# FC2 of a Swin block as three float16 products, with gelu's output split on GpSimd

**Profile.** One profiled execution on the slowest core, in us unless ns is written; L12 is line 12 of the kernel. 1 busy time (PEld: TensorE's weight loads), 2 busy tenths in 40 slices (PEclk: granted clock), 3 DMA queues, 4 the chain that ended last, 5 costly groups with the idle time before them and its releaser, 6 DMA issues.

```text
span 2934.7 us, 141485 instructions
## 1 busy us (share of the span) xinstructions
PE 2835.0 (97%) x54820; PEld 2387.2 (81%) x54820; DVE 2404.5 (82%) x7142; ACT 2000.5 (68%) x3208; POOL 1758.0 (60%) x2088
## 2 busy tenths in 40 slices
PE   4999999999999999999999999999999999999997
PEld 2788888888878888888888888878888788888886
DVE  6888887888878888788888888878888788888885
ACT  2676776777767777667766776767777677677674
POOL 3566566566656666565665666656666556656655
PEclk9999999999999999999999999999999999999999
DMA  3444454445444554444444444445445444444441
GB/s 83 121 130 127 127 130 120 129 122 131 130 118 120 129 131 121 123 126 130 122 131 122 128 128 130 124 118 130 130 119 133 117 129 128 127 126 129 125 117 43
DMA packets 414934, 359.65 MB, mean 123 GB/s; under 512 B 63646, under 2 KB 414176, under 8 KB 414204
## 3 DMA queue, kind: packets, MB, share of 16 engines
q1 hardware_dynamic: 414220, 350.04, 45.8%
HBM read 193.29 MB, written 154.14 MB: 118 GB/s over the span
## 4 chain that ended last, share of the span: by engine, by line
PE 90%; ACT 5%; issue 2%; DVE 2%; POOL 0%; SPq 0%; DMA 0%; DVEq 0%; ACTq 0%; POOLq 0%
PE psum L512 19%; PE psum L494 11%; PE psum L420 8%; PE psum L476 8%; PE psum L538 7%; PE psum L553 6%; PE psum L601 6%; PE psum L632 6%; PE psum L633 6%; PE psum L430 5%; ACT probs L694 4%; PE psum L591 3%; PE psum L438 3%; PE psum L455 2%; PE psum L580 1%
## 5 line engine op out<-in xcount | busy, mean ns | idle before, releaser
L694 ACT ACTIVATE probs<-psum 113x784 f32<-113x784 f32 x768 | 632.3, 823 | 642.8 <-PE psum L494 639.7
L812 DVE TENSOR_REDUCE nmax<-psum 113x16 f32<-113x784 f32 x768 | 745.0, 970 | 148.0 <-PE psum L476 147.6
L383 POOL TENSOR_SCALAR ve<-mv 98x8 f32<-98x8 f32 (+1 forms) x264 | 63.6, 241 | 1082.3 <-DVE mv L841 1082.3
L512 PE MATMUL psum<-vbd,probs 128*49 128x18 f32 x24576 | 641.4, 198 | 4.1 <-issue 3.8
L512 PEld LDWEIGHTS psum<-vbd,probs 128*49 128x49 f32 x24576 | 631.5, 126 | 6.9 <-issue 6.2
L494 PE MATMUL psum<-qbd,kst 128*49 128x196 f16 x6144 | 401.6, 251 | 36.0 <-DVE xfl L847 25.8
L390 POOL TENSOR_TENSOR rs<-ve,half 98x8 f32<-98x8 f32 (+1 forms) x264 | 435.0, 1648 | 0.0
L395 POOL TENSOR_TENSOR xn<-xn,rs 98x768 f32<-98x768 f32 (+1 forms) x264 | 382.8, 1450 | 74.5 <-POOL rs L390 74.2
L836 DVE BATCH_NORM_STATS2 st<-tok 98x6 f32<-98x96 f32 x2080 | 359.4, 245 | 71.8 <-ACT tok L701 56.8
L476 PE MATMUL psum<-kbd,qst 128*49 128x196 f16 x6144 | 398.7, 250 | 5.7 <-DVE nmax L812 3.2
L386 POOL TENSOR_TENSOR xn<-tok,mv 98x768 f32<-98x768 f32 (+1 forms) x264 | 384.5, 1456 | 0.6 <-POOL ve L383 0.6
(11 more groups left out here) (90 smaller groups left out, 5638.2 us busy)
## 6 DMA issues: line engine op xcount, KB each, us to landing
stack_pages<-nat SPq DMA_DIRECT2D x256, 294.0 KB, 3.1
kst<-stack_pages SPq DMA_DIRECT2D x256, 220.5 KB
qbd<-stack_pages SPq DMA_DIRECT2D x1024, 55.1 KB
stack_pages<-nat SPq DMA_DIRECT2D x256, 147.0 KB, 2.1
xr<-in_x_dram SPq DMA_DIRECT2D x224, 147.0 KB, 2.5
out_dram<-yr SPq DMA_DIRECT2D x224, 147.0 KB, 2.1
qst<-stack_pages SPq DMA_DIRECT2D x256, 73.5 KB
kbd<-stack_pages SPq DMA_DIRECT2D x1024, 18.4 KB
```

Of the source, the lines that this page charges most:

```text
L512: last = nc.tensor.matmul(dst[:, :, h, :], probs[:, b.c % 2, h // 4, p, h % 4 * L:(h % 4 + 1) * L], vbd[:, b.c % 4, p * NH + h, :, :], sta ...
L694: nc.scalar.activation(probs[0:PR, b.c % 2, u, :, :].rearrange("j (g q) k -> j g (q k)", g=2), psum[0:PR, B:B + 2, 0:2 * CH], ACT.Exp).the ...
L812: nc.vector.tensor_reduce(dst, psum[0:PR, A:A + 2, 0:2 * CH].rearrange("i g (q h j) -> i g q h j", q=2, j=L), axis=AX.X, op=ALU.max, negat ...
```

**Timings so far.**

- median of 3 runs: 2933.02 us (2930.35 to 2939.53)
- the profiled execution: 2936.45 us, span 2934.7 us
- granted TensorE clock: 0.994
- chain that ended last: TensorE 90%, ScalarE 5%

**Task.**

```python
f = _ln(x.transpose(0, 2, 3, 1), g1, b1)
win = _window_partition(jnp.roll(f, (-SS, -SS), axis=(1, 2)))
q, k, v = (win @ w_qkv + b_qkv) split into 12 heads
attn = softmax(einsum('bhid,bhjd->bhij', q, k) * scale + mask)
out = einsum('bhij,bhjd->bihd', attn, v) @ w_proj + b_proj
f = x + roll(_window_reverse(out), (SS, SS)).transpose(0, 3, 1, 2)
m = _ln(f.transpose(0, 2, 3, 1), g2, b2)
m = gelu(m @ w_fc1 + b_fc1, approximate=False) @ w_fc2 + b_fc2
return f + m.transpose(0, 3, 1, 2)
```

**Patch.** FC2's weights are multiplied by 64 and split into a float16 high and low part once, at the start. GpSimd splits gelu's output into a float16 high and low part for each band, at the start of an even step, and no longer adds the bias. TensorE computes FC2 as three float16 products in place of each float32 one, 12 of 196 columns for a band. ScalarE multiplies the accumulators by 1/64 and adds the bias, reading and writing the same PSUM bank, and VectorE then adds f as before.

```diff
--- before.py
+++ after.py
@@ -62,7 +62,6 @@
 
 LOAD, ORDER, TURN, BACK, QK, KEYS, VALUES, SCORE, STACK, PROB, WEIGH = 9, 7, 6, 5, 4, 3, 2, 2, 2, 0, -1
 AFTER = 8
-BIAS = -4
 HIDDEN, RESULT, STORE = (-5, -4), (-6, -5), (-7, -6)
 N_CONST = 9 + 6
 
@@ -140,6 +139,8 @@
         oT = sb("oT", [FULL, TOK])
         f = sb("f", [C, 8, TOK])
         hid = sb("hid", [FULL, 2, 3, PART])
+        hidh, hidl = sb("hidh", [FULL, 2, 3, PART], F16), sb("hidl", [FULL, 2, 3, PART], F16)
+        w2h, w2l = sb("w2h", [FULL, 3, C], F16), sb("w2l", [FULL, 3, C], F16)
         yr = sb("yr", [C, 2, WS, SIDE])
 
         psum = ctx.enter_context(nc.psum_tensor("psum", [128, 8, 512], F32))
@@ -178,7 +179,8 @@
         p_made, exp_done = sem("p_made"), sem("exp_done")
         pv_made, o_inverted, o_normed = sem("pv_made"), sem("o_inverted"), sem("o_normed")
         ot_made, o_in, proj_made, f_made = sem("ot_made"), sem("o_in"), sem("proj_made"), sem("f_made")
-        f_biased = sem("f_biased")
+        w2_split = sem("w2_split")
+        hid_high, hid_low, w2_wide, y_scaled = sem("hid_high"), sem("hid_low"), sem("w2_wide"), sem("y_scaled")
         fc1_made, gelu_done, fc2_made, y_made = sem("fc1_made"), sem("gelu_done"), sem("fc2_made"), sem("y_made")
 
         block = ctx.enter_context(nc.Block())
@@ -367,13 +369,15 @@
                 nc.gpsimd.tensor_copy(end[:, :, 0:WS - SHIFT], src[:, :, SIDE - WS + SHIFT:SIDE])
                 nc.gpsimd.tensor_copy(end[:, :, WS - SHIFT:WS], src[:, :, 0:SHIFT]).then_inc(x_ordered, 1)
 
-            def add_bias(b):
-
-                if first(b, 0):
-                    pool.wait_ge(consts_in, 16 * N_CONST)
-                pool.wait_ge(t_made, b.step(AFTER).count(1, 1))
+            def split_hidden(b):
+                n = b.c % 2
+                pool.wait_ge(gelu_done, b.count(1, 1))
+                wait(pool, fc2_made, b.count(1, -1))
                 alone(pool)
-                nc.gpsimd.tensor_scalar(f[:, b.c % 8, :], f[:, b.c % 8, :], vec[:, BF:BF + 1], None, ALU.add).then_inc(f_biased, 1)
+                nc.gpsimd.tensor_copy(hidh[:, n, :, :], hid[:, n, :, :]).then_inc(hid_high, 1)
+                pool.wait_ge(hid_high, b.count(1, 1))
+                alone(pool)
+                nc.gpsimd.tensor_tensor(hidl[:, n, :, :], hid[:, n, :, :], hidh[:, n, :, :], ALU.subtract).then_inc(hid_low, 1)
 
             def normalise(b):
                 n, groups = b.c % 2, kinds(b) * PAIRS
@@ -397,14 +401,16 @@
 
             def step(t):
                 filling = t.i is None and t.c < 0
+                if not odd(t):
+                    for offset in RESULT:
+                        if has(t.step(offset)):
+                            split_hidden(t.step(offset))
                 if filling and has(t.step(ORDER)):
                     order_x(t.step(ORDER))
                 if turns(t.step(TURN)):
                     normalise(t.step(TURN))
                 if not filling and has(t.step(ORDER)):
                     order_x(t.step(ORDER))
-                if has(t.step(BIAS)):
-                    add_bias(t.step(BIAS))
 
             steps(pool, step)
 
@@ -621,16 +627,19 @@
                 b = t.step(RESULT[n])
                 if not has(b):
                     return
+                pe.wait_ge(hid_low, b.count(1, 1))
                 if n == 0:
-                    pe.wait_ge(gelu_done, b.count(1, 2))
                     if turns(t.step(TURN)):
                         pe.wait_ge(tokens_in, t.step(TURN).count(1, 1))
                     else:
                         wait(pe, y_made, b.count(1))
+                if first(b, 0):
+                    pe.wait_ge(w2_wide, 2)
                 for s in range(2):
                     dst = psum[0:C, D + n, s * PART:(s + 1) * PART]
-                    nc.tensor.matmul(dst, w2[:, 0, :], hid[:, b.c % 2, s, :], start=True, stop=False)
-                    last = nc.tensor.matmul(dst, w2[:, 1 + s, :], hid[:, b.c % 2, 2, :], start=False, stop=True)
+                    for k, (weights, part) in enumerate(((0, s), (1 + s, 2))):
+                        for m, (w, h) in enumerate(((w2h, hidh), (w2h, hidl), (w2l, hidh))):
+                            last = nc.tensor.matmul(dst, w[:, weights, :], h[:, b.c % 2, part, :], start=k + m == 0, stop=k == 1 and m == 2)
                 last.then_inc(fc2_made, 1)
 
             def step(t):
@@ -733,7 +742,15 @@
                 b = t.step(HIDDEN[n])
                 at = (B, A)[n]
                 act.wait_ge(fc1_made, b.count(1, 1))
+                wait(act, hid_low, b.count(1, -1))
                 nc.scalar.activation(hid[:, b.c % 2, :, :], three_parts(at), ACT.Gelu, scale=1 / GAIN).then_inc(gelu_done, 1)
+
+            def scaled(t, n):
+                b = t.step(RESULT[n])
+                if first(b, 0):
+                    act.wait_ge(consts_in, 16 * N_CONST)
+                act.wait_ge(fc2_made, b.count(1, 1))
+                nc.scalar.activation(psum[0:C, D + n, 0:TOK], psum[0:C, D + n, 0:TOK], ACT.Identity, bias=vec[:, BF:BF + 1], scale=1 / GAIN).then_inc(y_scaled, 1)
 
             def step(t):
                 def run(offset, stage, *more):
@@ -763,6 +780,8 @@
                     run(QK, queries_keys_high)
                     if turns(t.step(BACK)):
                         back_high(t)
+                    run(RESULT[0], scaled, 0)
+                    run(RESULT[1], scaled, 1)
 
             steps(act, step)
 
@@ -796,6 +815,13 @@
             nc.vector.tensor_tensor(w1l[:, :], wide1[:, :], w1h[:, :], ALU.subtract)
             nc.vector.tensor_tensor(wl[:, :], wide[:, :], wh[:, :], ALU.subtract).then_inc(weights_set, 1)
 
+            def split_w2():
+                nc.vector.tensor_scalar(w2[:, :, :], w2[:, :, :], GAIN, None, ALU.mult).then_inc(w2_wide, 1)
+                dve.wait_ge(w2_wide, 1)
+                nc.vector.tensor_copy(w2h[:, :, :], w2[:, :, :]).then_inc(w2_split, 1)
+                dve.wait_ge(w2_split, 1)
+                nc.vector.tensor_tensor(w2l[:, :, :], w2[:, :, :], w2h[:, :, :], ALU.subtract).then_inc(w2_wide, 1)
+
             def key_zeros():
                 nc.vector.memset(kbd[:, :, :, :], 0.0)
                 nc.vector.memset(qst[:, :, :, :], 0.0).then_inc(keys_zero, 1)
@@ -863,8 +889,7 @@
 
             def result(t, n):
                 b = t.step(STORE[n])
-                dve.wait_ge(fc2_made, b.count(1, 1))
-                dve.wait_ge(f_biased, b.count(1, 1))
+                dve.wait_ge(y_scaled, b.count(1, 1))
                 back = b.step(-2)
                 wait(dve, y_out[back.c % 8], back.used(8, X_IN[back.c % 8])) if has(back) else None
                 dst, src, res, inner = yr[:, b.c % 2, :, :], psum[0:C, D + n, 0:TOK], f[:, b.c % 8, :], BANDS - 1
@@ -908,6 +933,7 @@
                     key_zeros()
                 if first(t, 1 - TURN):
                     stack_zeros()
+                    split_w2()
 
             steps(dve, step)
 
```

**Predicted.** The prediction took TensorE, busy for 97% of the span, to bound the kernel where the change acts. A gain of 0.6 us for each of 128 pairs, 77 us in all, took 2933 us to 2856 us, range 2838 to 2900.

**Outcome.** The edit hardly moved the run time (-0.44%).

The changed kernel takes 2926.18 us (median of 8 runs, 2919.60 to 2930.10) against 2937.82 us (median of 8, 2929.96 to 2942.37) for the kernel before. The ratio is 0.9956, with a 95% interval of 0.9939 to 0.9974: faster by 0.4%, and 70 us above the forecast of 2856 us (5 us of them because the kernel before has its median at 2938 here and had it at 2933 then).

A forecast was written before the change was run, and what follows sets the result against it.

The forecast's parts named there:

- The price of FC2: On TensorE, FC2 of two bands falls from about 2.7 us to 2.0 us as 24 float16 products of 0.083 us.
- The split of gelu's output: GpSimd's copy and subtraction, 4 us for both bands with hand-overs, lie off the path with under 1 us to spare.
- The forecast of 0.75 us for the copy: GpSimd's copy of 588 elements, twice per pair, takes about 0.75 us, judged by 343 elements in 493 ns.
- ScalarE's scaling: Two added ScalarE operations of roughly 0.5 us each fall in an idle stretch before the next exponential; counted as nothing.
- The step that failed first: Of 0.65 to 0.7 us saved on FC2 per pair, 0.6 us was counted as gain, 77 us in all.
- the bound: VectorE's 0.61 us of idle time before the first maximum after FC2; any larger gain runs into VectorE's backlog.
- The step that was left out: The sum counted 128 pairs of bands alike, with no term for loop turns, entry or last steps.

**Why the prediction was right in its direction and wrong in its size.**

The prediction was 2856 us, 77 us less than the 2933 us it started from, as 0.6 us for each of 128 pairs of bands; measured were 2926 against 2938 us, a gain of 12 us (ratio 0.9956, interval 0.9939 to 0.9974).

**The price of FC2 was right.** It was expected to fall from 2.7 to 2.0 us per pair; the 24 float16 products take 2.02 us, 0.084 us apart, and 96 weight columns load behind each of them. TensorE's busy time fell by 66 us (2835 to 2769).

**GpSimd was right in the steady pairs.** The split of gelu's output was expected to take 4 us for two bands and to end before FC2 needs it, with under 1 us to spare. Copy and subtraction take 673 and 1305 ns, and the second band's split ends 0.7 us ahead of its use. The forecast kept it off the path throughout, and that was wrong in the last steps: there TensorE waited for it 6 times, 6.1 us in all, 3.7 us of them behind the last FC1. The forecast of 0.75 us for the copy is also low for its source (343 elements in 493 ns make 0.85 us for 588), but with 0.67 us measured nothing hung on it. **ScalarE's scaling was rightly counted as nothing**: without it a steady pair took 21.71 us instead of 21.67.

**The step that failed first, and the main cause: what limits the steady pair once FC2 is short.** The prediction took VectorE's idle time ahead of the first maximum (0.61 us) as the bound, and counted 0.6 us per pair. But the product behind FC2 waits for the low part of the normalised tokens, which VectorE makes at the end of a chain that does not begin with FC2: the last product of queries and keys on TensorE, ScalarE's copy of queries and keys (0.82 us), ScalarE's high part of the tokens (0.81 us), VectorE's low part (0.97 us). In the kernel before, the product behind FC2 started 0.54 to 0.68 us after the end of that chain; behind the shorter FC2 it starts 0.26 us after it in every steady pair, so the chain now ends last. That left FC2 0.35 us to give, and a steady pair fell by 0.33 us (22.00 to 21.67), 42 us in all instead of 77. With ScalarE's two copies in the other order, so that the low part is ready before FC2 ends, the changed kernel's pair fell to 21.39 us, 0.61 us below the kernel before, and the whole kernel to 2892 us (ratio 0.9799). The same exchange in the kernel before left its pair at 21.97 us (22.00).

That 0.61 us equals VectorE's idle time in the kernel before, but this is chance and does not bear out the bound. From the start of FC2 to the next product TensorE took 2.75 us before and 2.12 us with the exchange, which is FC2's own saving, and VectorE still had 0.28 us of idle time at that place. In the kernel before, the exchange alone raised that idle time to 0.91 us and gained nothing in the pair.

**The step that was left out: everything that is not a steady pair.** The sum has no term for the turns of the loop, the entry and the last steps. There the changed kernel lost 25 us of its 42: 18 us at the six turns of the loop, where each costs 8.2 us instead of 5.2, and 7 us at entry, in the last steps and after them. At a turn VectorE restarts after 2.6 to 2.9 us in which it waits for nothing that the profile shows, and TensorE waits for it in both kernels, a little longer in the kernel before. What the changed kernel has more of are three things. A table load of ScalarE has come to stand behind the wait for FC1, 1.26 us of TensorE's time at each turn, 7.6 us of the 18. TensorE stands still for another 1.8 to 2.2 us ahead of the turn's first products of probabilities and values. And TensorE's records show the clock at 0.50, that is 1.2 instead of 2.4 GHz, for 6.8 us at every turn, 41 us in all against 20.5 us in the kernel before; how the other 10 of the 18 us divide between these last two was not tested. With a loop body twice as long, so with two turns instead of six, the changed kernel took 2886 us and the kernel before 2919 us: the distance between them rose from 12 to 33 us, and the turns account for 9 us of that rise in the profiled executions.

The sum of both: -42 us in the steady pairs and +25 us outside them make the 17 us between the two profiled spans. The medians lie 12 us apart; the other 5 us are the spread of the runs, as the profiled execution was the fastest of the changed kernel's eight.

Two places of the Trainium skill bear on this. "ScalarE: Activation LUTs", What ACT_TABLE_LOAD costs, gives about 1283 ns for a table load; the traces have 1283 ns for each. "Runtime: NRT & Kernel Launch", Instruction fetch mechanics, says that a taken branch whose target is not in the current window of two pages forces the target's instructions to be fetched before execution goes on. The trace agrees as far as it goes: VectorE's idle time of this kind stands in it 6 times, once for each turn back, 16.7 us in all. Ahead of the turn's first products of probabilities and values, TensorE's sequencer has no record of a wait or of another instruction for 1.7 to 2.2 us, and at each turn of the changed kernel an instruction packet of 16384 bytes ends 1.3 to 1.5 us before its records go on. So fetching is the likely reason for that standstill, but no run here separates it from what else a turn does. Why it lies on the changed kernel's path and hardly on the other's, and whether more instructions in the body cause it, was not tested and stays open.

**What to carry to other kernels.**

When an operation on the busiest engine gets shorter, follow what the instruction behind it waits for, back through the other engines, to where that chain starts: if it starts before the shortened operation, the gain ends where the chain ends. Here the rows of the kernel before had the number: the product behind FC2 started 0.54 to 0.68 us after that chain's end, and where that end set the start, in the changed kernel, the hand-over took 0.26 us. So some 0.35 us were to be had and not 0.6. Then look at how often the program leaves its steady state (turns of a loop, the last steps) and compare those places too. Where a wait is added ahead of a function that needs its table loaded, look in the trace whether the load still runs before the long wait.

**What the runs showed of the hardware.**

- The order of two waits in the source ahead of gelu moved the table load behind the longer wait in 111 places instead of 7. TensorE's gaps for it add up to 144 us, 1.28 us each, and the kernel became 140 us slower.
- A turn of the loop cost 5.2 us in the kernel before and 8.2 us in the changed one, in the mean of six; with a body of 64 bands 5.4 and 10.0 us in the mean of two. A turn is not a constant of the loop alone. Single turns of the kernel before cost 3.0 to 8.3 us, most where the granted clock was 0.50 for longest (10.2 us) and least where it never fell.
- TensorE's idle time of 2.73 and 1.77 us at the first turn was followed by a granted clock of 0.50 from about 508.9 to 515.7 us, in which 48 products of probabilities and values took 2.19 us instead of 1.24 us.
- At each of the six turns of the changed kernel an instruction packet of 16 KB ended 1.3 to 1.5 us before TensorE's sequencer went on after its standstill ahead of the first products of probabilities and values (at the first turn 508.77 and 510.30 us).
